# Flamingo two-layer block: folds of the second layer gathered in the feed-forward waits, four score banks in two more groups, the first residual in PSUM

**Profiler page.** How to read it: one execution, slowest core, us unless ns; L and a number is a source line. 1 busy time by engine, 2 the same in 40 slices (tenths; PEclk the granted TensorE clock), 3 DMA queues, 4 the chain that set the end, 5 groups by cost and what they waited for, 6 DMA issues and landing times.

```text
span 201.1 us, 3751 instructions; the slowest of 8 cores (200.0 to 201.1 us)
## 1 busy us (share of the span) xinstructions
PE 185.2 (92%) x1503; PEld 147.7 (73%) x1503; DVE 129.0 (64%) x285; ACT 110.2 (55%) x221; POOL 31.5 (16%) x39
## 2 busy tenths in 40 slices
PE   7787999989999999979887989999999999999993
PEld 7686886875788575548565679778878877669973
DVE  2237499289567988885667450659887889716403
ACT  2101365565266557886484701489687697583900
POOL 0104004002224506046651010000000000001000
PEclk9999999999999999999999999999999999999999
DMA  4999999999999999999999999999902406100001
GB/s 86 288 312 316 354 342 349 337 330 332 342 359 315 321 311 334 340 320 247 357 328 320 349 334 329 313 328 342 322 22 75 191 0 209 49 0 0 3 3 46
DMA packets 10132, 49.54 MB, mean 246 GB/s; under 512 B 1268, under 2 KB 1876, under 8 KB 6148
## 3 DMA queue, kind: packets, MB, share of 16 engines
q1 hardware_dynamic: 10116, 49.31, 74.3%
HBM read 49.08 MB, written 0.23 MB: 245 GB/s over the span
## 4 chain that ended last, share of the span: by engine, by line
PE 58%; DVE 17%; DMA 13%; ACT 4%; SPq 3%; issue 2%; POOL 1%; DVEq 0%
PE ps L441 11%; PE ps L602 11%; DMA wo<-in_wo 7%; DMA wq<-in_wq 7%; PE ps L549 6%; PE ps L822 3%; PE ps L558 3%; PE ps L810 3%; PE ps L588 3%; DVE roped L1117 3%; PE ps L485 3%; PE ps L534 2%; PE ps L575 2%; DVE ffn L1076 2%; PE ps L764 2%
## 5 line engine op out<-in xcount | busy, mean ns | idle before, releaser
L441 PE MATMUL ps<-xnT,wq 128*128 128x112 f32 x256 | 32.2, 276 | 1.3 <-ACT xnT L833 0.7
L441 PEld LDWEIGHTS ps<-xnT,wq 128*128 128x128 f32 x256 | 30.9, 192 | 2.7 <-issue 1.3
L602 PE MATMUL ps<-wo,lat 128*112 128x384 f32 (+2 forms) x104 | 31.4, 432 | 1.1 <-DMA wo<-in_wo 1.1
L838 ACT ACTIVATE prob<-ps,mxn 112x375 f32<-112x375 f32 x32 | 18.2, 572 | 15.6 <-DVE mxn L1103 15.5
L1103 DVE TENSOR_REDUCE mxn<-ps 112x1 f32<-112x375 f32 x32 | 17.2, 546 | 8.7 <-PE ps L549 8.1
L602 PEld LDWEIGHTS ps<-wo,lat 128*112 128x112 f32 x104 | 15.7, 177 | 8.8 <-DMA wo<-in_wo 2.0
L1076 DVE SCALAR_TENSOR_TENSOR ffn<-ffn 128x512 f16<-128x512 f32 x32 | 20.2, 685 | 1.1 <-ACT ffn L910 0.8
L1393 POOL TENSOR_SCALAR ffn<-ffn 128x1024 bf16<-128x1024 int32 x16 | 16.5, 1041 | 25.6 <-ACT ffn L901 23.6
L549 PE MATMUL ps<-kvT,qd 128*112 128x375 f16 x96 | 20.3, 327 | 0.2
L709 PE MATMUL ps<-ones 128*128 128x128 f32 x114 | 17.9, 310 | 2.4 <-POOL half_neg L1379 1.0
L709 PEld LDWEIGHTS ps<-ones 128*128 128x128 f32 x114 | 15.9, 216 | 3.8 <-ACT ps L1011 1.3
(11 more groups left out here) (142 smaller groups left out, 281.7 us busy)
## 6 DMA issues: line engine op xcount, KB each, us to landing
ffn<-in_ffn SPq DMA_DIRECT2D x16, 1024.0 KB, 19.2
wo<-in_wo SPq DMA_DIRECT2D x8, 1024.0 KB, 17.4
wq<-in_wq SPq DMA_DIRECT2D x7, 1024.0 KB, 13.4
kcq<-in_kcq SPq DMA_DIRECT2D x8, 768.0 KB, 19.7
qrkr<-in_qrkr SPq DMA_DIRECT2D x4, 640.0 KB, 22.0
kckv<-in_kckv SPq DMA_DIRECT2D x8, 256.0 KB, 17.8
qrkr<-in_qrkr SPq DMA_DIRECT2D x4, 512.0 KB, 15.9
wq<-in_wq_first SPq DMA_DIRECT2D x4, 256.0 KB, 6.3
```

The costliest lines, as they stand in the source:

```text
L441: last = nc.tensor.matmul(ps[:, qh_bank(G, h), h * S:(h + 1) * S], wq[:, G % 2, h, c], xnT[:, c], start=(c == 0), stop=(c == DK - 1))
L602: last = nc.tensor.matmul(ps[0:S, bank, cols], lat[:, G % 2, h], wo[:, G % 2, h, cols], start=(first and h == 0), stop=(final and h == HG ...
L838: nc.scalar.activation(prob[0:S, h, :], ps[0:S, sc_bank(G, h), 0:L], ACT.Exp, bias=mxn[0:S, h:h + 1], accum_out=rsum[0:S, h:h + 1]).then_i ...
```

**Timings so far.**

| quantity | before |
|---|---|
| time, median of 3 runs | 204.28 us (203.48 to 221.07) |
| time of the profiled execution | 203.11 us |
| its span, slowest core | 201.1 us |
| PE busy | 185.2 us (92%) |
| DVE busy | 129.0 us (64%) |
| ACT busy | 110.2 us (55%) |
| POOL busy | 31.5 us (16%) |
| granted TensorE clock, mean of each die | 0.999 and 1.000 |
| read from memory | 49.08 MB, 245 GB/s over the span |

**Task.**

```python
x = x + tanh(g_xattn[0]) * L0_xattn(layernorm(x), ctx, ...)   # 16 heads, queries roped
x = x + tanh(g_ffn[0])   * L0_ffn(layernorm(x), w1, b1, w2, b2)
x = x + tanh(g_xattn[1]) * L1_xattn(layernorm(x), ctx, ...)   # queries not roped
x = x + tanh(g_ffn[1])   * L1_ffn(layernorm(x), W0, bias0, W1, bias1)

# attention, per head: q = x Wq;  qb = q w_kc_q (384);  (layer 0: rope);
#   q_r = qb W_qr (64);  k_r = kv_r W_kr (64);  attn = softmax(q_r k_r^T)
#   ctx_c = attn kv_r (128);  ctx_lat = ctx_c w_kc_kv;  out = ctx_lat Wo
# L0_ffn: both linears quantise x to 8 bits (after a layer norm) and w to -1, 0, 1
#   h = gelu(bitlinear(x, w1, b1));  bitlinear(h, w2, b2)
```

**Change tried.** Four things change. The folds `wt` and `v_` of groups 4 to 7 move: `wt(4)`, `wt(5)`, `v_(4)` and `v_(5)` stand around the transposes at the start of the feed-forward part, `wt(6)` among the waits for squares, and `v_(6)` and `wt(7)` after the second product, in place of 8 of 11 warming products; only `v_(7)` is in step 4. Groups 3 and 4 get four score banks. The attention output of layer 0 is scaled by its gate on ACT, and the residual x is added to it in PSUM by a product with the identity, so that the moments and the centred values are read from PSUM and x is copied out later. In the queue the last loads of layer 0 (`kckv(3)`, `wo(3)`) go ahead of those of groups 4 and 5, and the loads of groups 6 and 7 move as well.

```diff
-        FOUR_BANKS = (2 * GROUPS - 1,)
+        FOUR_BANKS = (GROUPS - 1, GROUPS, 2 * GROUPS - 1)
@@ the queue
             load_wo(2)
+            load_ffn(0, 7, 8)
+            load_kckv(3)
+            load_wo(3)
             load_kcq(4)
             load_qrkr(4)
-            load_ffn(0, 7, 8)
-            load_kckv(3)
             load_kcq(5)
             load_qrkr(5)
-            load_wo(3)
-            load_kcq(6)
-            load_qrkr(6)
             sp.wait_ge(terned, 2 * 2)
...
             load_wq(4)
+            load_kcq(6)
+            load_qrkr(6)
+            load_kcq(7)
+            load_qrkr(7)
             load_wq(5)
...
-            load_kcq(7)
-            load_qrkr(7)
@@ PE
+            def residual(ly, i):
+                if ly == 0:
+                    pe.wait_ge(x_added, 1)
+                bank, cols = (OUT0, OUT1)[ly][i]
                 nc.tensor.matmul(ps[0:S, bank, cols], ident[0:S, 0:S], x[0:S, cols],
+                                 start=(ly == 0), stop=False)
             def last_step(G):
+                ly = layer(G)
                 for h in range(HG):
                     scores(G, h)
-                for h in range(HG - 1):
+                for h in range(HG - ly):
                     out_(G - 1, (h,))
+                if ly == 1:
+                    residual(1, 0)
+                turn(G)
+                if ly == 0:
+                    total(1)
+                pv(G)
+                if ly == 1:
+                    residual(1, 1)
+                    keep_warm(1, QDB)
+                lat_(G)
+                if ly == 0:
+                    residual(0, 0)
+                    residual(0, 1)
+                else:
+                    out_(G - 1, (HG - 1,))
+            def first_folded_step(G):
+                for h in range(HG):
+                    scores(G, h)
+                qh(G + 1, (2,))
+                qh(G + 1, (3,))
+                v_(GROUPS + 3)
+                keep_warm(2, lat_bank(G))
                 turn(G)
                 pv(G)
+                qd_(G + 1)
                 lat_(G)
@@ PE, layer 0's feed-forward part
+            wt(GROUPS)
             wt(GROUPS + 1)
-            wt(GROUPS + 2)
-            v_(GROUPS + 1)
+            v_(GROUPS)
             pe.wait_ge(xq_made, 1)
...
-            v_(GROUPS + 2)
+            v_(GROUPS + 1)
             pe.wait_ge(xqT_out, 1)
+            pe.wait_ge(x_kept, 2)
...
-            for done in (gelued, squared):
-                for n in range(4):
-                    pe.wait_ge(done, n + 1)
-                    keep_warm(WARM_EVENT, DOWN[0][0])
+            for n in range(4):
+                pe.wait_ge(gelued, n + 1)
+                keep_warm(WARM_EVENT, DOWN[0][0])
+            wt(GROUPS + 2)
+            for n in range(2, 4):
+                pe.wait_ge(squared, n + 1)
+                keep_warm(WARM_EVENT, DOWN[0][0])
...
-            keep_warm(WARM_NORM, QHB)
+            v_(GROUPS + 2)
+            wt(GROUPS + 3)
+            keep_warm(WARM_FOLD, QHB)
@@ DVE
             def add_first(_):
                 dve.wait_ge(out_done, out_count(GROUPS - 2))
-                link(nc.vector.scalar_tensor_tensor(x[0:S, :], ps[0:S, OUTB, :], gates..., x[0:S, :], ...))
+                nc.vector.tensor_tensor(x[0:S, :], x[0:S, :], ps[0:S, OUTB, :],
+                                        ALU.add).then_inc(x_added, 1)
...
-            add_attention()
-            moments(2)
+            moments_of_sums(0)
             nc.vector.tensor_scalar(VE, VAR, 1.0 + EPS, EPS * EPS, ...).then_inc(f0_var, 1)
-            link(nc.vector.tensor_scalar(xc[0:S], x[0:S, :], MEAN, None, ALU.subtract))
+            for bank, cols in OUT0:
+                last = nc.vector.tensor_scalar(xc[0:S, cols], ps[0:S, bank, cols], MEAN, ...)
+            link(last)
...
+            for bank, cols in OUT0:
+                nc.vector.tensor_copy(x[0:S, cols], ps[0:S, bank, cols]).then_inc(x_kept, 1)
```

More of the change, by code:

```diff
@@ L61 @@
 SPLIT_PV = 0
-WARM_START, WARM_ROPE, WARM_EVENT, WARM_SCALE, WARM_NORM = 10, 3, 2, 3, 11
+WARM_START, WARM_ROPE, WARM_EVENT, WARM_SCALE, WARM_FOLD, WARM_NORM = 10, 3, 2, 3, 3, 11
 def flamingo(nc, w, tab, out_d):
@@ L228, in flamingo @@
             sem("f1_" + n) for n in ("w_high", "w_low", "up", "gelu", "down", "rounded", "x")]
+        x_added, x_kept = sem("x_with_three_groups"), sem("x_with_attention")
         f0_scaled, f0_odd = sem("f0_scale"), sem("f0_odd_quarters_scaled")
         dve_chain = sem("dve_chain")
-        FOUR_BANKS = (2 * GROUPS - 1,)
+        FOUR_BANKS = (GROUPS - 1, GROUPS, 2 * GROUPS - 1)
         def layer(G):
@@ L256, in wt_bank @@
         def wt_bank(G):
-            return (WTB, WTB, QHB, WTB)[G - GROUPS]
+            return (WTB, QHB, OUTB, WTB)[G - GROUPS]
         def lat_bank(G):
@@ L493, in wt @@
                 loaded(pe, qrkr_in, G)
-                if G == GROUPS + 1:
+                if G == GROUPS:
                     pe.wait_ge(inv_made, 2)
@@ L522, in qd_ @@
                 else:
-                    pe.wait_ge(v_out, GROUPS - 1 if G == GROUPS else GROUPS)
+                    pe.wait_ge(v_out, G + 1 - GROUPS)
                     pe.wait_ge(qh_out, G + 1)
@@ L595, in out_ @@
                     pe.wait_ge(lat_out, G + 1)
-                first = G in (0, GROUPS - 1, GROUPS)
+                first = G in (0, GROUPS)
                 final = G in (GROUPS - 2, GROUPS - 1, 2 * GROUPS - 1)
@@ L606, in out_ @@
                         last.then_inc(out_done, 1)
-            def residual(i):
-                bank, cols = OUT1[i]
+            def residual(ly, i):
+                if ly == 0:
+                    pe.wait_ge(x_added, 1)
+                bank, cols = (OUT0, OUT1)[ly][i]
                 nc.tensor.matmul(ps[0:S, bank, cols], ident[0:S, 0:S], x[0:S, cols],
-                                 start=False, stop=False)
+                                 start=(ly == 0), stop=False)
             def total(g):
                 pe.wait_ge(summed, g + 1)
-                pe.wait_ge(*((lat_out, 2), (wt_out, 1))[g])
+                pe.wait_ge(*((lat_out, 2), (qr_out, GROUPS))[g])
                 pe.wait_ge(const_made, 2)
@@ L622, in last_step @@
             def last_step(G):
+                ly = layer(G)
                 for h in range(HG):
                     scores(G, h)
-                for h in range(HG - 1):
+                for h in range(HG - ly):
                     out_(G - 1, (h,))
-                residual(0)
+                if ly == 1:
[7 more added lines that the diff above has]
+                    keep_warm(1, QDB)
@@ L629, in last_step @@
+                lat_(G)
[11 more added lines that the diff above has]
+                keep_warm(2, lat_bank(G))
                 turn(G)
                 pv(G)
-                residual(1)
@@ L632, in last_step @@
-                keep_warm(1, QDB)
+                qd_(G + 1)
                 lat_(G)
-                out_(G - 1, (HG - 1,))
             def step(G):
[L639 to L646, removed]
@@ L647, in step @@
-                if G == 2 * GROUPS - 1:
+                if G % GROUPS == GROUPS - 1:
                     last_step(G)
                     return
+                if G == GROUPS:
+                    first_folded_step(G)
+                    return
+                ly, n, before = layer(G), G + 1, G % GROUPS >= 1
+                gap0, gap1, gap3 = (((2,), (3,), ()), ((2,), (3,), ()), ((0, 1), (2, 3), ()), None,
+                                    None, ((0,), (1,), (2, 3)), ((0,), (1,), (2, 3)))[G]
@@ L650, in step @@
                 scores(G, 0)
                 qh(n, gap0)
-                if before and not queries:
-                    out_(G - 1, (0,))
                 scores(G, 1)
                 qh(n, gap1)
-                if before and not queries:
-                    out_(G - 1, (1,))
                 scores(G, 2)
-                if queries and before and ly == 0:
+                if before and ly == 0:
                     qb(n, 0)
                 scores(G, 3)
-                if last_of_0:
-                    wt(GROUPS)
@@ L664, in step @@
-                if queries and ly == 0:
+                if ly == 0:
                     for j in range(1 if before else 0, QK):
                         qb(n, j)
-                if G == GROUPS:
-                    wt(GROUPS + 3)
                 qh(n, gap3)
-                if before and queries:
+                if before:
                     out_(G - 1, (0,))
-                if last_of_0:
-                    out_(G - 1, (2,))
                 turn(G)
-                if G == GROUPS:
-                    v_(GROUPS + 3)
@@ L677, in step @@
-                if last_of_0:
-                    total(1)
-                if before and queries:
+                if before:
                     out_(G - 1, (1,))
                 pv(G)
-                if last_of_0:
-                    v_(GROUPS)
                 if G == 0:
@@ L687, in step @@
```

(58 more changed lines are left out.)

**Forecast.** The prediction took a chain passing between engines to bound the kernel around the change; 2.9 us at the scale (L1291) and 0.9 us in layer 1's first step sum to 3.8 us, giving 200.4 us, range 198.3 to 203.3.

**Effect.** The kernel now needs 1.2% less time.

The changed kernel took 202.06 us (median of 5 runs) beside 204.28 us before (median of 5 runs), a ratio of 0.988 with a 95% interval of 0.985 to 0.991: about 2.4 us less by the ratio, 2.2 by the medians. Ratios here, and differences said to be over the compared runs, leave out executions in which one half of the chip was disturbed or which took over 1.5% longer than the fastest of the same kernel. Later the same kernel was timed again on two chips, with ratios of 0.994 (0.990 to 0.999) and 0.992 (0.987 to 0.997).

What follows compares the result with a forecast made beforehand.

Steps and rivals of the forecast that it cites:

- the sum: The forecast saving: 2.9 us at DVE's scale (L1291) and 0.9 us at the start of layer 1, 3.8 us in all.
- step 3: In layer 0, without wt(4) and v_(4) and with four score banks, it was to reach lat_ about 0.7 us earlier.
- The wait for wo(3) goes: Output product of group 3: its weights land near 82 instead of 89.4, so the wait of 1.4 us goes.
- DVE's scale ahead of the feed-forward part (L1291) 2.9 us sooner: Ahead of the feed-forward part, the scale was to come at 93.4 us instead of 96.33, 2.9 us saved.
- a power that POOL takes behind its clips: On POOL ahead of that scale: clips end at 92.6, the power at about 93.4; this chain moves only 0.7 us.
- The feed-forward part keeps its length: In the feed-forward part the folds replace warming products, so its length was to stay the same.
- its strongest way to no gain: Reordered loads of groups 5 to 7 land late, PE stands in order ahead of the transposes, time ends at 205 us.
- Step 4: In layer 1, ACT's fold copy (0.60 us) moves ahead, turn starts about 0.4 us sooner: 0.9 us saved.

**Why the prediction was right, and where a step of it failed.**

The prediction was 200.4 us, 3.8 us less, with a range of 198.3 to 203.3. The kernel took 202.06 us beside 204.28, inside the range, with the forecast sign and 0.6 of the size (2.4 us by the ratio). That it fell inside is in part luck: a step that gained more than forecast stood against a wait that the sum did not hold, and in the two later timings the medians were 203.96 and 204.71 us, beyond the range.

**The main cause of the outcome.** The reordering and the shorter step 3 speed up every core by the time the last output product of layer 0 starts (86.6 us instead of 89.5 on core 0), and a core that finds the weights of group 5 there is 4.8 us shorter (core 0, 196.3 us against 201.1). But the load of wo(3) waits until 75.9 us for its buffer, and now nothing but one chunk and one small load stand ahead of it: nothing is issued for 17 us, the queue falls to 98 to 228 GB/s from 74 to 78 (317 to 350 before), and the weights of group 5 land when PE already wants them. Six of eight cores waited 0.8 to 2.4 us for them, ahead of transposes that didn't need them. When the kernel was timed again beside the one before, the typical core (the median of the eight) gained 3.1 us and the slowest of each run 1.1 us, and the kernel's time is the slowest core's. With the loads of group 4 alone put back ahead of wo(3) the kernel took 201.8 us beside 203.5 for the changed one over the compared runs (intervals of the ratio to before 0.983 to 0.994 and 0.990 to 0.999), the queue stayed at 300 GB/s or more, and one core waited 0.83 us.

**The wait for wo(3) goes: right.** The load of the last output weights, wo(3), was to land near 82 us and landed between 80.1 and 83.1 on all eight cores; the product that had waited until 89.46 started at 86.57 without a wait. The wait that went was 1.13 us of PE on core 0, up to 1.2 on five others and nothing on two, so the typical core had less to gain than the core that was read. With wo(3) put back behind all loads of groups 4 and 5 the wait was 3.0 to 4.6 us and the kernel took 207.1 us.

**DVE's scale ahead of the feed-forward part (L1291) 2.9 us sooner, held back by a power that POOL takes behind its clips: the size about right on core 0, the reason wrong.** There it came 3.3 us sooner. I had `lat_` only 0.7 us earlier and the power ready at 93.4. `lat_` came 1.7 us earlier, the power was ready at 92.2, and DVE, which I had at 92.4, arrived at 93.0. So POOL's chain moved with DVE's and did not bind.

**The feed-forward part keeps its length, and nothing is lost ahead of it: this step failed.** It kept 21.6 us where the weights were there in time (core 0, before and after); the median over the cores was 22.1 and the longest 24.3. And ahead of it the median core's transposes gained 0.6 us, where the end of the output product had gained 1.7: the wait for the weights of group 5. The prediction named that very wait as its strongest way to no gain, at 205 us, and then put it into the sum at nothing. I counted the bytes ahead of each load, but not how long the queue would be left with nothing to do. That the load of wo(3) is held until 75.7 us I had in a row.

**Step 4, the first step of layer 1, gives 0.9 us: the mechanism right, the size too small.** It gave 1.5 us on the median core (26.2 to 24.8 us from the norm's transposes to `turn` of group 5). The forecast came from ACT's copy of the fold, 0.60 us, out of the way of the weight splits, and from a `turn` 0.4 us sooner. On core 0 the splits start 1.94 us behind `turn` instead of 2.75, which is 0.8 us, and `turn` itself stands 0.65 us sooner behind the norm's transposes. Before the change the chain of waits runs through the copy and the splits:

```profile
134.59 0.60 ACT ropeq L868
135.19 0.95 ACT ffn L910
136.17 1.89 DVE ffn L1076 x3
```

**The clock** wasn't in the sum at all. In the changed kernel's first profile the granted clock fell below its upper level (0.58 to 0.88 over a window of 5 us) on four of eight cores, each time behind a wait for a load. On the slowest core I estimate that 2.8 of the 5.0 us lost came from it: the first product of the feed-forward part took 5.38 us instead of 3.66. On another core a wait of 2.40 us left the clock up. With six warming products in the gap the clock stayed up on all eight cores, but every core then paid for the products, and the time was 202.8 us beside 203.5 over the compared runs, which is not clear of noise.

**What stays open.** Why the loads of group 5 land later than the dry stretch alone explains, and why on some cores and not on others. What stands behind a load seems to play a part: with wo(3) put behind the loads of groups 4 and 5 it was issued at the same time as before the change, with the same loads ahead, but with the bias loads and wq(4) directly behind it, and landed 14.3 to 17.4 us after its issue instead of 10.8 to 13.9. How much of this falls to group 5 isn't settled: with the broadcast bias loads cut to a seventh, four cores still waited 1.1 to 1.9 us. Nor is the gain in time with group 4's loads ahead clear of noise in four runs, though the waits went.

**What to carry to other kernels.**

When loads share one queue whose issues wait in program order, look at each load's gate as well as at the bytes ahead of it: a load that waits long for its buffer belongs behind enough free loads to keep the queue fed until then. Look also at what is set free right behind a load that is needed soon when a gated load moves away. Work that is moved out of a stretch also moves its deadline: the folds used to fill the wait for the output weights, and where they now stand, their own weights come just too late. And with eight cores look at the spread of the spans, and read the place of a wait on several of them before pricing it: a change that leaves a wait to chance gives the gain to the typical core and not to the one that sets the time.

**What the runs showed that I had not expected.**

A wait of 4.4 us on PE cost more than its length: in the kernel with wo(3) behind the loads of groups 4 and 5 the granted clock was 0.59 over the window from 90 to 95, and the output product took 6.14 us instead of 3.68, so that 2.5 us came on top. A wait of 2.85 us made the fold behind it 2.83 us long instead of 1.53.

A load issued behind the dry stretch took long: on the slowest core of the changed kernel's first profile, qrkr(5) landed 15.2 us after its issue at 79.14. From 78 to 90 the queue of this core moved 279 GB/s, where it had moved 325 before the change. The dry stretch isn't all of this: with group 4's loads put back the same core moved 306 GB/s from 74 to 78, and still only 299 from 78 to 90. The Trainium skill, "DMA: Bandwidth & Descriptors", section "Two DMAs through the same engine are not ordered", says that nothing orders transfers across the 16 engines. One core's landings agree: on core 5 of the same profile qrkr(5), issued at 77.40, landed at 94.1, after the first bias load, issued at 78.96 and landed at 92.6. No run here splits a landing by engine.
